# One attention and MLP layer in fp32: a new order of the steps on all engines

## The diff under test

All lists are replaced by new ones; the functions that carry out the steps are the same, line for line. The number of steps stays the same for each engine, apart from steps that cross from one list into the next. On TensorE, the queries' first half (Q.0) of group 0 now stands ahead of KV and of the first Z, and the five Z stand elsewhere. Within the loop KT, XT, S and DN change places, and on GpSimd B.3 moves to the end of the pass. In the last groups the down products (DN) are spread among other steps. The diff, cut to the core:

```diff
 FIRST = {
     "tensor": """
-        XT.0:0 XT.1:0 KV:0 Z.6:0 Q.0:0 Q.1:0 KX:0 Z.2:0 SC:0 KB:0 KT:0 S.0.0:0 S.0.1:0 S.0.2:0 PT.0.0:0 S.0.3:0
-        PT.0.1:0 S.1.0:0 S.1.1:0 XT.0:1 S.1.2:0 XT.1:1 PT.0.2:0 S.1.3:0 KV:1 PT.0.3:0 KX:1 Q.0:1 Q.1:1 PV.0:0 PW.0:0
-        WO.0:0 PT.1.0:0 PT.1.1:0 Z.5:0 PT.1.2:0 KB:1 KT:1 PT.1.3:0 PV.1:0 PW.1:0 WO.1:0 S.0.0:1 X1T.0:0 Z.1:0 S.0.1:1
-        X1T.1:0 XT.0:2 S.0.2:1 G.0:0 U.0:0 XT.1:2 S.0.3:1 G.1:0 U.1:0 PT.0.0:1 S.1.0:1 G.2:0 U.2:0 KV:2 S.1.1:1 Z.4:0
-        G.3:0 KX:2 PT.0.1:1 U.3:0 G.4:0 S.1.2:1 U.4:0 DN.0:0 PT.0.2:1 DN.1:0 DN.2:0 S.1.3:1 G.5:0 U.5:0 PT.0.3:1 G.6:0
-        Q.0:2 Q.1:2 DN.3:0 U.6:0 PV.0:1 PW.0:1 G.7:0
+        XT.0:0 XT.1:0 Q.0:0 KV:0 KX:0 Q.1:0 SC:0 KB:0 KT:0 S.0.0:0 S.0.1:0 S.0.2:0 S.0.3:0 S.1.0:0 XT.0:1 PT.0.0:0
+        S.1.1:0 PT.0.1:0 S.1.2:0 XT.1:1 PT.0.2:0 S.1.3:0 KV:1 PT.0.3:0 Z.5:0 KX:1 Q.0:1 Q.1:1 PV.0:0 PW.0:0 KB:1
+        WO.0:0 PT.1.0:0 Z.2:0 PT.1.1:0 PT.1.2:0 PT.1.3:0 Z.4:0 PV.1:0 PW.1:0 KT:1 WO.1:0 S.0.0:1 Z.1:0 X1T.0:0 S.0.1:1
+        X1T.1:0 S.0.2:1 G.0:0 XT.0:2 U.0:0 PT.0.0:1 S.0.3:1 G.1:0 XT.1:2 U.1:0 Z.6:0 S.1.0:1 G.2:0 U.2:0 S.1.1:1
+        PT.0.1:1 DN.0:0 G.3:0 U.3:0 PT.0.2:1 DN.1:0 S.1.2:1 G.4:0 U.4:0 DN.2:0 G.5:0 S.1.3:1 KV:2 U.5:0 PT.0.3:1 KX:2
+        DN.3:0 Q.0:2 G.6:0 U.6:0 PV.0:1 PW.0:1 Q.1:2 G.7:0
     """,
     "scalar": """
-        SW.0:0 XT.0:0 SW.1:0 SW.2:0 XT.1:0 SW.3:0 W.0:0 KE:0 W.1:0 QH.0:0 W.2:0 QH.1:0 SW.4:0 W.3:0 KV:0 KH:0 KT:0
-        W.4:0 W.5:0 W.6:0 S.0.0:0 S.0.1:0 E.0.0:0 W.7:0 S.0.2:0 E.0.1:0 PT.0.0:0 S.0.3:0 E.0.2:0 PT.0.1:0 S.1.0:0 VH:0
...
+        SW.0:0 SW.1:0 SW.2:0 XT.0:0 XT.1:0 W.0:0 SW.3:0 KE:0 QH.0:0 KV:0 QH.1:0 SW.4:0 W.1:0 W.2:0 W.3:0 KH:0 KT:0
+        W.4:0 W.5:0 S.0.0:0 S.0.1:0 E.0.0:0 S.0.2:0 W.6:0 E.0.1:0 S.0.3:0 E.0.2:0 S.1.0:0 XT.0:1 W.7:0 PT.0.0:0 W.8:0
...
 
 ORDER = {
     "tensor": """
-        U.7:3 WO.0:2 G.8:3 KB:1 KT:1 PT.1.0:2 DN.4:3 U.8:3 PT.1.1:2 DN.5:3 G.9:3 PT.1.2:2 DN.6:3 U.9:3 PT.1.3:2 G.10:3
-        U.10:3 PV.1:2 PW.1:2 S.0.0:1 G.11:3 WO.1:2 S.0.1:1 U.11:3 DN.7:3 X1T.0:2 DN.8:3 S.0.2:1 DN.9:3 X1T.1:2 DN.10:3
-        S.0.3:1 DN.11:3 G.0:2 U.0:2 PT.0.0:1 XT.0:0 S.1.0:1 G.1:2 U.1:2 G.2:2 U.2:2 DN.0:2 G.3:2 U.3:2 S.1.1:1 G.4:2
-        U.4:2 PT.0.1:1 XT.1:0 DN.1:2 G.5:2 S.1.2:1 U.5:2 DN.2:2 PT.0.2:1 KV:0 S.1.3:1 G.6:2 U.6:2 PT.0.3:1 Q.0:0 KX:0
-        Q.1:0 PV.0:1 DN.3:2 PW.0:1 G.7:2
+        U.7:3 WO.0:2 KB:1 G.8:3 PT.1.0:2 DN.4:3 U.8:3 PT.1.1:2 DN.5:3 G.9:3 PT.1.2:2 DN.6:3 U.9:3 PT.1.3:2 G.10:3
+        U.10:3 PV.1:2 KT:1 PW.1:2 G.11:3 S.0.0:1 WO.1:2 S.0.1:1 U.11:3 X1T.0:2 DN.7:3 DN.8:3 S.0.2:1 DN.9:3 X1T.1:2
+        DN.10:3 DN.11:3 S.0.3:1 G.0:2 U.0:2 XT.0:0 S.1.0:1 G.1:2 U.1:2 G.2:2 U.2:2 PT.0.0:1 S.1.1:1 G.3:2 U.3:2 DN.0:2
+        XT.1:0 PT.0.1:1 DN.1:2 G.4:2 S.1.2:1 U.4:2 PT.0.2:1 DN.2:2 G.5:2 KV:0 U.5:2 G.6:2 KX:0 PT.0.3:1 S.1.3:1 DN.3:2
+        U.6:2 Q.0:0 PV.0:1 Q.1:0 PW.0:1 G.7:2
     """,
...
     "gpsimd": """
-        B.3:2 N.1.0:1 B.4:2 QA:0 KV:0 QH:0 XB.0:1 XB.1:1 B.5:2 N.1.1:1 LNS.0:1 B.6:2 N.1.2:1 N.1.3:1 B.7:2 B.8:2 B.9:2
-        LNS.1:1 B.10:2 B.11:2 N.0.0:0 B.0:1 N.0.1:0 YS.0:2 N.0.2:0 B.1:1 B.2:1 YS.1:2 N.0.3:0
+        KV:0 B.4:2 XB.0:1 QA:0 QH:0 N.1.0:1 B.5:2 N.1.1:1 XB.1:1 N.1.2:1 N.1.3:1 B.6:2 B.7:2 B.8:2 LNS.0:1 B.9:2
+        N.0.0:0 LNS.1:1 B.10:2 B.11:2 N.0.1:0 B.0:1 N.0.2:0 B.1:1 B.2:1 YS.0:2 N.0.3:0 B.3:1 YS.1:2
     """,
...
 LAST = {
     "tensor": """
...
-        PT.1.3:14 G.10:13 U.10:13 PV.1:14 PW.1:14 S.0.0:15 WO.1:14 S.0.1:15 G.11:13 DN.7:13 S.0.2:15 U.11:13 X1T.0:14
-        DN.8:13 DN.9:13 DN.10:13 X1T.1:14 S.0.3:15 PT.0.0:15 G.0:14 DN.11:13 U.0:14 S.1.0:15 G.1:14 U.1:14 PT.0.1:15
-        G.2:14 S.1.1:15 U.2:14 G.3:14 U.3:14 DN.0:14 PT.0.2:15 G.4:14 U.4:14 DN.1:14 S.1.2:15 G.5:14 DN.2:14 U.5:14
-        DN.3:14 PT.0.3:15 S.1.3:15 G.6:14 U.6:14 PV.0:15 PW.0:15 G.7:14 U.7:14 WO.0:15 G.8:14 PT.1.0:15 U.8:14 DN.4:14
-        PT.1.1:15 G.9:14 PT.1.2:15 DN.5:14 U.9:14 PT.1.3:15 G.10:14 DN.6:14 PV.1:15 PW.1:15 U.10:14 G.11:14 WO.1:15
-        U.11:14 X1T.0:15 DN.7:14 DN.8:14 DN.9:14 X1T.1:15 DN.10:14 DN.11:14 G.0:15 U.0:15 G.1:15 U.1:15 G.2:15 U.2:15
...
+        DN.6:13 PV.1:14 KT:15 DN.7:13 PW.1:14 S.0.0:15 G.10:13 U.10:13 WO.1:14 S.0.1:15 DN.8:13 G.11:13 S.0.2:15
+        DN.9:13 U.11:13 S.0.3:15 X1T.0:14 X1T.1:14 PT.0.0:15 DN.10:13 G.0:14 U.0:14 S.1.0:15 DN.11:13 PT.0.1:15 G.1:14
+        U.1:14 G.2:14 U.2:14 S.1.1:15 G.3:14 U.3:14 PT.0.2:15 G.4:14 DN.0:14 S.1.2:15 U.4:14 DN.1:14 PT.0.3:15 DN.2:14
+        G.5:14 U.5:14 PV.0:15 G.6:14 PW.0:15 U.6:14 S.1.3:15 G.7:14 U.7:14 WO.0:15 DN.3:14 PT.1.0:15 DN.4:14 G.8:14
+        U.8:14 PT.1.1:15 DN.5:14 G.9:14 PT.1.2:15 U.9:14 DN.6:14 G.10:14 PT.1.3:15 U.10:14 PV.1:15 PW.1:15 G.11:14
+        WO.1:15 DN.7:14 U.11:14 X1T.0:15 DN.8:14 X1T.1:15 DN.9:14 G.0:15 U.0:15 DN.10:14 DN.11:14 G.1:15 U.1:15 G.2:15
+        U.2:15 G.3:15 U.3:15 G.4:15 DN.0:15 U.4:15 DN.1:15 G.5:15 DN.2:15 U.5:15 G.6:15 U.6:15 DN.3:15 G.7:15 U.7:15
+        DN.4:15 DN.5:15 G.8:15 U.8:15 G.9:15 U.9:15 DN.6:15 G.10:15 U.10:15 DN.7:15 G.11:15 U.11:15 DN.8:15 DN.9:15
     """,
```

More of the change, by code:

```diff
@@ L100 @@
[L100 to L104, removed]
@@ L105 @@
-        QH.0:2 B.5:0 A1.7:0 E.1.3:1 KV:2 W.33:0 KT:2 PT.1.0:1 W.34:0 B.6:0 A1.8:0 PT.1.1:1 B.7:0 PT.1.2:1 PT.1.3:1
-        W.35:0 A1.9:0 A1.10:0 O2.1:1 S.0.0:2 B.8:0 B.9:0 S.0.1:2 E.0.0:2
+        SW.0:0 SW.1:0 SW.2:0 XT.0:0 XT.1:0 W.0:0 SW.3:0 KE:0 QH.0:0 KV:0 QH.1:0 SW.4:0 W.1:0 W.2:0 W.3:0 KH:0 KT:0
+        W.4:0 W.5:0 S.0.0:0 S.0.1:0 E.0.0:0 S.0.2:0 W.6:0 E.0.1:0 S.0.3:0 E.0.2:0 S.1.0:0 XT.0:1 W.7:0 PT.0.0:0 W.8:0
+        E.0.3:0 S.1.1:0 W.9:0 PT.0.1:0 VH:0 S.1.2:0 XT.1:1 PT.0.2:0 W.10:0 S.1.3:0 E.1.0:0 KE:1 W.11:0 W.12:0 W.13:0
@@ new lines @@
+        E.1.1:0 PT.0.3:0 KV:1 KH:1 W.14:0 W.15:0 QH.0:1 E.1.2:0 O2.0:0 QH.1:1 W.16:0 E.1.3:0 W.17:0 PT.1.0:0 W.18:0
+        PT.1.1:0 W.19:0 PT.1.2:0 PT.1.3:0 O2.1:0 W.20:0 KT:1 W.21:0 W.22:0 S.0.0:1 VH:1 X1T.0:0 S.0.1:1 E.0.0:1
+        X1T.1:0 S.0.2:1 W.23:0 E.0.1:1 W.24:0 W.25:0 XT.0:2 A1.0:0 E.0.2:1 S.0.3:1 W.26:0 A1.1:0 PT.0.0:1 B.0:0
+        S.1.0:1 E.0.3:1 W.27:0 PT.0.1:1 S.1.1:1 A1.2:0 W.28:0 B.1:0 A1.3:0 XT.1:2 E.1.0:1 PT.0.2:1 B.2:0 S.1.2:1 B.3:0
+        A1.4:0 S.1.3:1 KE:2 A1.5:0 PT.0.3:1 W.29:0 W.30:0 E.1.1:1 W.31:0 B.4:0 A1.6:0 KV:2 O2.0:1 QH.0:2 QH.1:2 W.32:0
@@ L107 @@
+        KH:2 A1.7:0 B.5:0 W.33:0 E.1.2:1 E.1.3:1 PT.1.0:1 W.34:0 B.6:0 PT.1.1:1 B.7:0 A1.8:0 PT.1.2:1 W.35:0 A1.9:0
+        PT.1.3:1 KT:2 A1.10:0 O2.1:1 S.0.0:2 B.8:0 B.9:0 E.0.0:2 S.0.1:2
     """,
     "vector": """
-        XT.0:0 SW.0:0 XT.1:0 SW.1:0 SW.2:0 WE.0:0 SW.3:0 WE.1:0 WA.0:0 Q.0:0 WE.2:0 Q.1:0 WE.3:0 KV:0 KH:0 WA.1:0 IN:0
-        VB:0 WA.2:0 WE.4:0 WA.3:0 WE.5:0 SW.4:0 WA.4:0 WE.6:0 WE.7:0 WA.5:0 S.0.0:0 S.0.1:0 R.0.0:0 WA.6:0 S.0.2:0
-        R.0.1:0 WA.7:0 PT.0.0:0 S.0.3:0 PM.0.0:0 PT.0.1:0 S.1.0:0 WE.8:0 WE.9:0 PM.0.1:0 S.1.1:0 WE.10:0 WA.8:0
@@ L112 @@
[L112 to L121, removed]
@@ L122 @@
-        R.1.3:1 PM.1.1:1 WE.34:0 WE.35:0 A1.8:0 PT.1.2:1 A2.8:0 WA.33:0 PM.1.2:1 PT.1.3:1 VB:2 WA.34:0 PM.1.3:1 A1.9:0
-        WA.35:0
+        SW.0:0 SW.1:0 XT.0:0 SW.2:0 XT.1:0 WE.0:0 SW.3:0 WE.1:0 Q.0:0 KV:0 WE.2:0 WA.0:0 Q.1:0 WA.1:0 IN:0 WE.3:0 KH:0
+        WA.2:0 WE.4:0 WA.3:0 VB:0 SW.4:0 WA.4:0 S.0.0:0 WE.5:0 S.0.1:0 WE.6:0 WA.5:0 R.0.0:0 S.0.2:0 WE.7:0 R.0.1:0
+        S.0.3:0 WA.6:0 R.0.2:0 S.1.0:0 WE.8:0 WA.7:0 PT.0.0:0 XT.0:1 WA.8:0 S.1.1:0 PM.0.0:0 R.0.3:0 WE.9:0 PT.0.1:0
+        S.1.2:0 WE.10:0 XT.1:1 PT.0.2:0 PM.0.1:0 WA.9:0 S.1.3:0 WA.10:0 VL:0 WE.11:0 KV:1 WA.11:0 WE.12:0 PM.0.2:0
@@ new lines @@
+        R.1.0:0 WA.12:0 WE.13:0 Q.0:1 WE.14:0 PT.0.3:0 PM.0.3:0 WE.15:0 WA.13:0 WA.14:0 R.1.1:0 WA.15:0 O3.0:0 WE.16:0
+        WA.16:0 WE.17:0 Q.1:1 LN1.0:0 WA.17:0 R.1.2:0 KH:1 PT.1.0:0 WE.18:0 R.1.3:0 PT.1.1:0 PM.1.0:0 WE.19:0 PM.1.1:0
+        PT.1.2:0 PM.1.2:0 PT.1.3:0 WE.20:0 PM.1.3:0 WA.18:0 LNS.0:0 WE.21:0 O3.1:0 WA.19:0 VB:1 WA.20:0 WE.22:0
+        LN2.0:0 WE.23:0 LN1.1:0 LNS.1:0 S.0.0:1 X1T.0:0 LN2.1:0 S.0.1:1 X1T.1:0 WA.21:0 WA.22:0 R.0.0:1 S.0.2:1 VL:1
+        WE.24:0 XT.0:2 WE.25:0 A1.0:0 R.0.1:1 WA.23:0 R.0.2:1 A2.0:0 WA.24:0 S.0.3:1 A1.1:0 PT.0.0:1 S.1.0:1 WE.26:0
@@ new lines @@
+        A2.1:0 PM.0.0:1 WA.25:0 R.0.3:1 WA.26:0 PT.0.1:1 S.1.1:1 WE.27:0 A1.2:0 WE.28:0 A2.2:0 A1.3:0 WA.27:0 A2.3:0
+        XT.1:2 WE.29:0 WA.28:0 PM.0.1:1 S.1.2:1 A1.4:0 PT.0.2:1 S.1.3:1 A1.5:0 A2.4:0 PT.0.3:1 WE.30:0 WA.29:0 KV:2
+        R.1.0:1 PM.0.2:1 WE.31:0 R.1.1:1 PM.0.3:1 Q.0:2 WE.32:0 WA.30:0 A2.5:0 O3.0:1 WA.31:0 Q.1:2 WE.33:0 WA.32:0
+        A1.6:0 A2.6:0 A1.7:0 A2.7:0 LN1.0:1 WE.34:0 R.1.2:1 LNS.0:1 PT.1.0:1 KH:2 WA.33:0 PM.1.0:1 R.1.3:1 PT.1.1:1
+        A1.8:0 PM.1.1:1 A2.8:0 PT.1.2:1 WE.35:0 PM.1.2:1 WA.34:0 A1.9:0 PT.1.3:1 PM.1.3:1 A2.9:0 WA.35:0 VB:2
@@ L124 @@
     """,
     "gpsimd": """
[L126 to L130, removed]
@@ L131 @@
-        B.11:0 N.0.0:2 B.0:1 YS.0:0 N.0.1:2 B.1:1 N.0.2:2 N.0.3:2 B.2:1 KV:2 YS.1:0
```

(23 more changed lines are left out.)

97 lines of the change are left out of this document (47 added, 50 removed).

## The computation

```python
q = rope(heads(x @ Wq)); k = rope(x @ Wk); v = x @ Wv     # 16 heads of 32, one key and value head
scores = q @ k.T * 32 ** -0.5 + mask                      # causal, a window of 128 tokens
x = layernorm(x + (softmax(scores) @ v) @ Wo + bo)
gate = silu((x @ fp8(gate_w)) * gate_scale)               # 512 -> 1536
up = (x @ fp8(up_w)) * up_scale
x = layernorm(x + ((gate * up) @ fp8(down_w)) * down_scale)
```

## The kernel as it stood

| | before |
|---|---|
| median of 3 runs, us | 1024.12 (1022.63 to 1026.78) |
| profiled execution, us | 1024.84 |
| its span, us | 1023.1 |
| TensorE busy, us | 953.9 (93%) |
| VectorE busy, us | 828.2 (81%) |
| ScalarE busy, us | 623.0 (61%) |
| GpSimd busy, us | 453.0 (44%) |
| DMA, MB | 96.36 |

### One profiled run, no edit

How to read it: one execution, slowest core, us unless ns; L and a number is a source line. 1 busy time by engine, 2 the same in 40 slices (tenths; PEclk the granted TensorE clock), 3 DMA queues, 4 the chain that set the end, 5 groups by cost and what they waited for, 6 DMA issues and landing times.

```text
span 1023.1 us, 21247 instructions
## 1 busy us (share of the span) xinstructions
PE 953.9 (93%) x7289; PEld 782.5 (76%) x7289; DVE 828.2 (81%) x1704; ACT 623.0 (61%) x1953; POOL 453.0 (44%) x592
## 2 busy tenths in 40 slices
...
GB/s 204 243 122 211 98 80 95 54 150 43 162 2 165 40 109 95 48 157 43 163 1 159 46 104 101 42 163 40 165 2 151 54 126 79 43 124 1 43 1 41
DMA packets 80155, 96.36 MB, mean 94 GB/s; under 512 B 9240, under 2 KB 60848, under 8 KB 75952
## 3 DMA queue, kind: packets, MB, share of 16 engines
...
## 4 chain that ended last, share of the span: by engine, by line
PE 83%; DVE 6%; ACT 3%; issue 3%; DMA 2%; POOL 1%; SPq 0%; ACTq 0%; DVEq 0%; POOLq 0%
PE down L815 16%; PE gu L801 16%; PE gu L802 15%; PE pair L726 6%; PE turned L739 5%; PE turned L767 4%; PE turned L635 3%; PE turned L636 3%; PE turned L637 3%; PE pair L699 2%; PE pair L701 2%; PE pair L700 2%; PE turned L655 1%; PE turned L787 1%; DVE ptc L1070 1%
## 5 line engine op out<-in xcount | busy, mean ns | idle before, releaser
L1203 POOL TENSOR_TENSOR hid_lo<-mlp_tmp,hid_hi 128x256 fp32r<-128x256 f32 x192 | 141.6, 740 | 223.8 <-ACT hid_hi L930 223.4
L897 ACT ACTIVATE prob<-prob,top 128x128 f32<-128x128 f32 x512 | 198.2, 392 | 23.0 <-DVE top L1053 23.0
L801 PE MATMUL gu<-x1t_hi,gate_q 128*128 128x256 f16 x768 | 180.7, 276 | 0.9 <-DVE mlp_tmp L1118 0.4
L801 PE MATMUL gu<-x1t_hi,up_q 128*128 128x256 f16 x768 | 179.5, 274 | 0.0
L802 PE MATMUL gu<-x1t_lo,gate_q 128*128 128x256 f16 x768 | 179.2, 274 | 0.0
L802 PE MATMUL gu<-x1t_lo,up_q 128*128 128x256 f16 x768 | 178.8, 273 | 0.0
L1194 POOL TENSOR_TENSOR prob<-prob,recip 128x512 f32<-128x512 f32 x128 | 142.3, 1113 | 73.4 <-DVE recip L1058 73.0
L815 PE MATMUL down<-down_q,hid_hi 128*128 128x512 f32 x384 | 164.1, 427 | 0.1
L815 PE MATMUL down<-down_q,hid_lo 128*128 128x512 f32 x384 | 150.9, 393 | 0.0
L904 ACT ACTIVATE pt<-turned 128x512 f16<-128x512 f32 x128 | 76.0, 593 | 83.7 <-PE turned L739 83.5
L924 ACT ACTIVATE mlp_tmp<-gu,half_g 128x256 f32<-128x256 f32 x192 | 89.7, 468 | 61.0 <-PE gu L802 60.9
(11 more groups left out here) (120 smaller groups left out, 2155.5 us busy)
## 6 DMA issues: line engine op xcount, KB each, us to landing
...
```

The costliest lines, as they stand in the source:

```text
L801: nc.tensor.matmul(gu[:, i % 2, u, :], w[:, i, c, :], x1t_hi[:, c, :], start=(c == 0), stop=False)
L897: last = nc.scalar.activation(prob_of[a][:, h, :], prob_of[a][:, h, :], ACT.Exp, bias=top[:, h:h + 1], accum_out=total_of[a][:, h:h + 1])
L1203: nc.gpsimd.tensor_tensor(hid_lo[:, i % HID, :], hid_t[:, i % 2, :], hid_hi[:, i % HID, :].bitcast(F32), ALU.subtract).then_inc(hid_split[ ...
```

## On the chip

New time over old: 1.0111, so slower.

The changed kernel takes 1035.82 us in the median (1035.15 to 1036.34, 4 runs) beside 1024.55 us (1022.63 to 1026.78, 4 runs) for the kernel before on the same chip. The ratio is 1.0111, with a 95% interval of 1.0098 to 1.0124: it is 1.1% slower. The profiled execution took 1036.34 us, with a span of 1034.5 us.

What follows compares the result with a forecast made beforehand. The prediction took TensorE to bound the kernel in the loop, with gains only at the ends: 2 us until the scores, 2 us of the attention-output wait and 3 us in the drain, 7 us from 1024 to 1017 us, between 1008 and 1026.

Steps and rivals of the forecast that it cites:

- 4 us at the start: Before the loop: 2 us less until the first scores, plus 2 us of TensorE's later wait covered by moved products.
- 3 us in the last groups: In the drain, 884 to 942 us: gate, up and down products mixed among attention steps fill 3 of 4.0 us idle.
- nothing in the loop: In the twelve passes: TensorE busy 57.98 of 58 us with the same products, so a new order wins almost nothing.
- The way to the other side: In the loop: a score step 0.9 us late in twelve passes costs 11 us, ending at 1032 us; slower, chance 0.16.
- The other 2 us: At the start, 11 to 130 us: moved products cover 2 of 5.1 us TensorE waits for the attention output's low part.
- the end behind the last product stays: After 985 us: TensorE's 9.3 us idle is mostly the last group's own normalisation and does not change.

## Looking back

### Why the prediction was wrong

It forecast 1017 us, between 1008 and 1026, and the time was 1035.82 us, 1.1% over the kernel before. The forecast won 4 us at the start, 3 us in the last groups and nothing in the loop. In the profiled executions the start lost 5.6 us, of which 1.4 us came back in the first pass of the loop, the other eleven passes lost 5.7 us and the last groups 1.6 us.

**The main cause of the loss is the loop, which the forecast took as untouched.** It argued that TensorE is busy 57.98 of 58 us there, so that a new order could win nothing, and put the loop down at zero. That a full engine has nothing to win was taken to mean that it has nothing to lose. A pass (from one start of U.7, with which the loop's list begins, to the next) went from 57.73 to 58.25 us, 5.7 us in eleven passes. Three steps now stand where TensorE has too few products to lay over the other engines' answer, or break two neighbours apart: the queries' first half (Q.0) too soon behind the last scores (S.1.3), the turning of the probabilities (PT.1.0) too soon behind the output product (WO.0), and the turning of the keys (KT) between the two products of probabilities and values (PV.1 and PW.1). With these three places mended together (KX, a step of the keys and values, moved to right before Q.0, KT back to right ahead of PT.1.0, and the split of the keys on VectorE (KH) earlier for its sake) the changed kernel took 1027.69 us beside 1025.52 for the kernel before, ratio 1.0024 (1.0013 to 1.0035), with passes of 57.64 us in the mean. Of the 11.3 us that the change lost, 9 are gone: in the profiled executions 7 of them in the twelve passes and 2 at the start, where the changed kernel's own began the loop latest of six with the new first list. With the new loop lists in the kernel before, the passes were 58.33 us; with the new first list and the old loop, 57.77 us. So the loop's lists alone carry it.

The way to the other side that the forecast named was of this kind: a score step late in every pass, 0.9 us in each of twelve, 3 us won at the ends, and 1032 us. The mechanism was right, products that come late in every pass, though at other steps, and the size a little over half of it. That 1032 us lies near the measured time is luck: 0.52 us a pass came in place of 0.9, and the ends lost in place of winning. What was missing was its chance, and nothing in the rows read before could have given it. Each step's room would have had to be compared with the latency of what it waits for: about 1.8 us from the end of the last scores to Q.0, of which ScalarE and VectorE work 1.4 us.

**Four microseconds were to be won at the start; 3 to 5.6 were lost there.** Of these, 2 us were to come from putting the queries' first half ahead of the keys and values and of the eight turns of the identity (1.58 us). The step failed in two places. First, Q.0 could not start so much earlier: in the kernel before, VectorE had the low part of its weights ready at 16.83 us, only 1.4 us before its start, and in the changed kernel the low part of the tokens came at 17.24 us, so that it started at 17.39 us instead of 18.23. Second, it ended at 22.85 us instead of 21.31. Its products ran 0.21 us apart instead of 0.12, at the lower of the clock's two levels (1.2 instead of 2.4 GHz). TensorE had idled 5 us before the second turn of the tokens and another 1.5 us before the queries, where in the kernel before the keys' products and the turns of the identity ran up to the first query product. In five other runs with the new first list the spacing fell to 0.12 us in the midst of these products, at 20.0 to 20.8 us, and they ended at 21.3 to 21.8 us, so that even there nothing was won. What the forecast counted as dead time in front of the queries stood, by these traces, in front of the higher level; no run put the turns of the identity back alone, so that they bring it about is not shown. The Trainium skill, "TensorE: Matmul & The Clock Gate", section "Back-to-back issue gap", gives the spacing of an isolated product as its columns over 1.2 per ns at the lower level and over 2.4 per ns, plus 2.5 ns, at the higher. For 256 columns that is an estimate of 213 and 109 ns; the trace agrees with 0.21 us in the one kernel and, at 0.12 us for these split fp32 products, comes near it in the other.

Putting the tokens' split back where it was brought the second turn of the tokens 4 us forward and left the time at 1034.9 us. The turning of the queries then began as early as in the kernel before (21.42 and 21.41 us), but the first scores came at 39.91 us instead of 38.79, because GpSimd's step ahead of the parking took 1.74 us instead of 1.27 and the transfer back 8.05 us instead of 7.41. The other 2 us were to come from the wait for the attention output's low part; between 11 and 130 us it is 5.1 us in both kernels.

The loss at the handover to the loop arises behind all this, between the first gate product of group 0 (109.1 us in the kernel before, 108.6 to 110.4 in six runs with the new first list) and U.7 of that group: the way took 32.2 us with the old first list and 35.6 to 36.6 us with the new one. Its cause stays open. VectorE is busy there for 95% of the time in the changed kernel and 98% in the kernel before, with 3.3 us more work than before (34.78 and 31.45 us), and the rounding of the MLP's weights alone takes 13.7 us instead of 9.3. Putting 1.5 us of rounding back ahead of the first scores did not move the handover (144.83 us; 144.5 to 145.1 in four other runs with the new first list, 146.95 in the profiled run of the changed kernel), but it left these 13.7 us as they were. No run took rounding out of this stretch.

**Three microseconds were to be won in the drain.** They were to come from 4.0 us of idle time from 884 to 942 us; in the changed kernel that window, with 3.2 us, holds work that stands some 10 us earlier in the list. Over the whole way from U.7 of the group with which the last list begins to the last product TensorE's idle time rose from 7.0 to 8.7 us, and the way took 178.14 us instead of 176.58, or instead of 174.96 us in a run with the old last list and no stretch at the lower clock. With the loop mended it was 178.11 us, so the last list carries this loss without the loop's. It was not taken apart further. With the loop mended 0.24% is left: in the profiled executions 3.6 us at the first handover and 1.5 us in the last list, less 2.7 us that the twelve mended passes win against the kernel before. The forecast that the end behind the last product stays was right: it is 9.3 us in both kernels.
